# Layer normalisation with another VectorE instruction, and a new order of the first matrix products, in a two-layer attention and mixture-of-experts kernel on eight cores

## The chip, the cores and the metric

The kernel runs on all 8 cores of one Trainium2 chip. Each core has its own engines: TensorE (PE), VectorE (DVE), ScalarE (ACT), GpSimd (POOL) and SyncE (SP), which issues most transfers. The cores don't talk to each other: each takes 2 of the 16 sequences. The metric is the device time in microseconds of the slowest core; below, times are microseconds and, in the trace, counted from the first instruction of a core's span.

## What is computed

Reference, cut to what matters (x is 16 x 256 x 256, ctx the same, 16 heads of 16, 8 experts):

```python
def _layernorm(x):
    return (x - mean(x)) / sqrt(var(x) + 1e-5)

def _mha(xq, xk, xv, Wq, bq, Wk, bk, Wv, bv, Wo, bo, causal):
    q, k, v = xq @ Wq + bq, xk @ Wk + bk, xv @ Wv + bv      # per head
    scores = q @ k.T / 4                                    # masked if causal
    return concat(softmax(scores) @ v) @ Wo + bo

a = _layernorm(x)
h = _mha(a, a, a, ..1, causal=True)
x = x + _mha(h, ctx, ctx, ..2, causal=False)
# then: x + sum over the top 2 of 8 experts of w_e * (relu(_layernorm(x) @ W1_e + b1_e) @ W2_e + b2_e)
```

## The kernel before

Everything is fp32 by value. A product is made of three TensorE passes over operands split in a high and a low part (`HI`, `LO`, type fp32r): ScalarE writes the high part (a rounding copy), VectorE or GpSimd subtracts it from the raw value for the low part. So each weight and each activation has two instructions between its arrival (or its bank in PSUM) and the product that reads it. Each core has two sequences, 0 and 1, each with two attention layers, A (causal) and B; the four are "units" 0 to 3.

The order of the work is written out by hand. Every engine walks through the same ticks (`for tick in TICKS`, from -19 on). `JOBS_AT` lists the products of each tick in PE's order, `S_AT` and `T_AT` the ticks of the score products, `VALUES_AT` those of the weighted values, `SPLITS_AT` the splits of weights, `LOADS_AT` their loads. A pair such as `("k1", 1)` is a job: `xt` transposes the normalised input of a sequence, `k1`, `q1` and `v1` are the products for keys, queries and values of layer A (`k1` and `q1` in two halves a sequence, 0 and 1 for sequence 0), `fold` multiplies two weight matrices and `foldb` a bias vector with one of them, for layer B's queries. A job's result is taken out of its bank by ScalarE and VectorE (`evacuate`), at the same tick, or at the next if the job is in `LATE`, which holds k1-0, k1-1 and v1-0. The late jobs of the tick before go ahead of the tick's own.

Until the scores of the last unit are through, all jobs share three banks in turn (`banks_of_jobs`): a job waits until the result of the job three places before it has been taken out (`bank_free`, `read[...]`). Of sequence 0's jobs before, in order: xt-0, k1-0, k1-1, foldb, v1-0, q1-0, q1-1, xt-1, fold, k1-2, k1-3. So q1-0 waits for k1-1's bank.

The normalisation: `ln_stats` and `ln_variance` on VectorE, the power -0.5 on GpSimd (`root`, line 406), then `ln_normalise` (lines 621 to 625), twice for sequence 0 ahead of the ticks, for sequence 1 at the beginning of VectorE's tick -3 (`LN1_NORM`), ahead of that tick's evacuations; and once a sequence for the second layer norm. GpSimd's other early work are memsets of 128 x 2048 and 64 x 2048 for `stack_k` (`set_minus`, lines 412 to 418) and of `val` (lines 446, 447), in program order with `root`.

`keep_warm(n)` puts n products of zeros on PE: `WARM_UP` of them at the start, `WARM_AFTER[tick]` behind a tick's jobs. SyncE moves keys and queries into the stacked layouts that the scores read: `fill_keys` (line 346, six transfers of 128 KB, the last two behind the low part of k1) and `fill_queries` (line 362, four of 256 KB), in this order in its queue, one tick behind the last of their jobs. The scores of tick 0 (line 972) wait for all of the keys and the first of the queries. What the early part waits for on GpSimd and VectorE, in the code's words:

```python
dve.wait_ge(x_loaded[0], DMA_INC)
ln_stats(x_in[0], ln1)
ln_variance(ln1, 0)
ln_normalise(x_in[0], res2[0], ln1, 0)
dve.wait_ge(const_in, 2 * DMA_INC)
for n in range(EARLY_SPLITS):
    weight_low(n)
```

Of the kernel before, what the change touches and what calls it, by code (L numbers as in the profile page):

```python
# [31 lines left out]
ALU = mybir.AluOpType  # L32
# [3 lines left out]
P = 128  # L36
# [3 lines left out]
D = 256  # L40
# [35 lines left out]
S_START = (0, 9, 17, 25, 43, 53, 63, 71)  # L76
T_START = (13, 22, 30, 41, 58, 66, 75, 84)
BOTH_HALVES = (0, 1)
WARM_UP = 34
WARM_AFTER = {-19: 6, 3: 4, 4: 8, 5: 5, 6: 3}  # L80
S_AT = {start + i: 8 * m + i for m, start in enumerate(S_START) for i in range(HALF)}
T_AT = {start + i: 8 * m + i for m, start in enumerate(T_START) for i in range(HALF)}

JOBS_AT = {
# [85 lines left out]
def build(nc, x, ctxT, watt, w12, wg, bcol, brow, b2, const, out):  # L172
    ctx = ExitStack()
    with ctx:
        def sb(name, shape, dt):
            return ctx.enter_context(nc.sbuf_tensor(name, shape, dt))
# [51 lines left out]
        mv = sb("mv", [P, 2, 2], F32)  # L228
        rstd = sb("rstd", [P, 2], F32)
# [374 lines left out]
        def _(dve):  # L604
# [16 lines left out]
            def ln_normalise(src, dst, counter, q):  # L621
                dve.wait_ge(counter, LN_STEPS * q + 6)
                for t in range(2):
                    nc.vector.tensor_scalar(dst[:, t, :], src[:, t, :], mv[:, t, 0:1], rstd[:, t:t + 1],  # L624
                                            ALU.subtract, ALU.mult).then_inc(counter, 1)

            def row_max(g):
                m, h = g // 8, g % H
# [142 lines left out]
            for tick in TICKS:  # L771
                if tick in S_AT:
                    row_max(S_AT[tick])
                if LN1_NORM == tick:
                    ln_normalise(x_in[1], res2[1], ln1, 1)
                for q in range(B):
                    if LN2_VAR[q] == tick:
                        ln_variance(ln2, q)
                    if LN2_NORM[q] == tick:
                        ln_normalise(res2[q], x_in[q], ln2, q)  # L780
                for job in evacuations(tick):
                    evacuate(*job)
                if LN1_STATS == tick:
                    dve.wait_ge(x_loaded[1], DMA_INC)
                    ln_stats(x_in[1], ln1)
                    ln_variance(ln1, 1)
                for n in SPLITS_AT.get(tick - LOWS_LATER, ()):
                    if n not in POOL_SPLITS:
                        weight_low(n)

        @block.tensor
        def _(pe):
# [4 lines left out]
            def keep_warm(count):  # L797
                for _ in range(count):
                    nc.tensor.matmul(o_bank[:], zeros[:, 0:P], zeros, start=True, stop=True)  # L799

            keep_warm(WARM_UP)
            pe.wait_ge(const_in, 2 * DMA_INC)
# [207 lines left out]
            for tick in TICKS:  # L1010
# [11 lines left out]
                for each in jobs_at(tick):  # L1022
                    job(*each)
                keep_warm(WARM_AFTER.get(tick, 0))

# [52 lines left out]
```

## Time and profile before

| | us |
|---|---|
| median of 3 runs | 174.76 |
| lowest, highest | 173.78, 175.79 |
| the profiled execution | 175.21 |
| span of its slowest core (core 1) | 173.5 |
| spans of the eight cores | 168.6 to 173.5 |
| TensorE busy, core 1 | 158.2 (91%) |
| VectorE, ScalarE, GpSimd busy, core 1 | 110.0, 92.6, 75.0 |

The span is counted from the first to the last instruction of a core; the execution's own time is a little longer. Busy shares are means over stages of different kind, so the rows further down are from single stretches. In a row of an order in time, "x12" merges twelve instructions, the second number is the time that they cover, and square brackets hold the idle time ahead of them and what ended it. Records of pipelined matmuls overlap a little, so the distance between starts is shorter than the time covered.

### The profile page before, as it was taken

To read this page: it belongs to the slowest core of one execution; us is meant where nothing else is said; L and a number is where in the kernel's file an instruction comes from. 1 tells how busy PE (TensorE), PEld (TensorE's weight loads), DVE (VectorE), ACT (ScalarE), POOL (GpSimd) and SP (SyncE) were. 2 spreads that over 40 slices of the span, in tenths; PEclk is the share of its full clock that TensorE was granted. 3 is DMA by queue.
4 is the path that set the end of the run, shared out by engine and by line. 5 is a ranking of instruction groups with operands and counts; after the bars stand their busy time and mean duration, and the time that the engine had idled before them with its cause. 6 is when DMAs were issued, how large, how long until landed. Compare 5 with 4: busy or idle time off the path is not lost.

```text
span 173.5 us, 3475 instructions; the slowest of 8 cores (168.6 to 173.5 us)
## 1 busy us (share of the span) xinstructions
PE 158.2 (91%) x1248; PEld 136.9 (79%) x1248; DVE 110.0 (63%) x323; ACT 92.6 (53%) x184; POOL 75.0 (43%) x89
## 2 busy tenths in 40 slices
PE   6999189998897999998599999999999999999991
PEld 5788188987575788875596868688999999999991
DVE  0588944678989983899157977530575664743343
ACT  2035034281786789854276868579453445544530
POOL 8554980259689796632200000102522423463320
PEclk9999957999999999999569999999999999999999
DMA  4898425898545455789236000000000000010001
GB/s 108 233 260 256 138 64 84 216 262 204 146 127 128 141 149 137 164 143 297 70 79 158 10 2 4 2 2 4 0 0 0 4 2 4 7 53 4 0 0 60
DMA packets 15708, 16.15 MB, mean 93 GB/s; under 512 B 1515, under 2 KB 14539, under 8 KB 15691
## 3 DMA queue, kind: packets, MB, share of 16 engines
q1 hardware_dynamic: 15611, 15.86, 36.0%
q8 instruction: 10, 0.16, 0.4%
q14 instruction: 7, 0.06, 0.1%
q10 hardware_dynamic: 80, 0.07, 0.1%
HBM read 7.98 MB, written 0.52 MB: 49 GB/s over the span
## 4 chain that ended last, share of the span: by engine, by line
PE 79%; DVE 9%; DMA 5%; ACT 2%; POOL 1%; issue 1%; ACTq 1%; DVEq 0%; POOLq 0%; SPq 0%
PE g_bank L809 21%; PE s_bank L809 10%; PE s_bank L972 10%; PE o_bank L799 9%; PE t_bank L985 9%; PE o_bank L1006 8%; PE g_bank L817 6%; DMA stack_q<-mrow 3%; DVE res L624 3%; DMA stack_q<-staging_q 2%; PE g_bank L927 2%; PE g_bank L952 1%; PE g_bank L933 1%; DVE w_down L607 1%; DVE s_bank L643 1%
## 5 line engine op out<-in xcount | busy, mean ns | idle before, releaser
L500 ACT ACTIVATE prob<-t_bank 128x384 f32<-128x384 f32 (+1 forms) x64 | 32.9, 543 | 10.7 <-PE t_bank L985 9.3
L972 PE MATMUL s_bank<-stack_k,stack_q 128*128 128x256 f32 x128 | 29.3, 314 | 2.4 <-DVE mx L643 1.2
L985 PE MATMUL t_bank<-stack_q,stack_k 128*128 128x256 f32 x128 | 26.6, 298 | 2.7 <-DMA stack_q<-mrow 2.7
L972 PEld LDWEIGHTS s_bank<-stack_k,stack_q 128*128 128x128 f32 x128 | 19.9, 193 | 8.4 <-issue 6.3
L985 PEld LDWEIGHTS t_bank<-stack_q,stack_k 128*128 128x128 f32 x128 | 19.9, 196 | 5.0 <-DMA stack_q<-mrow 3.1
L477 POOL TENSOR_TENSOR staging_q<-raw_own,staging_q 128x512 fp32r<-128x512 f32 x10 | 12.9, 1291 | 22.6 <-ACT staging_q L561 22.5
L636 DVE TENSOR_REDUCE mx<-s_bank 128x2 f32<-128x512 f32 x32 | 20.7, 685 | 2.3 <-PE s_bank L972 1.8
L799 PE MATMUL o_bank<-staging_q 128*128 128x512 f32 x60 | 17.8, 451 | 1.4 <-POOL staging_q L410 1.4
L809 PE MATMUL g_bank<-act_t,w_up 128*128 128x256 f32 x132 | 17.5, 283 | 0.0
L809 PEld LDWEIGHTS g_bank<-act_t,w_up 128*128 128x128 f32 x132 | 16.3, 188 | 0.7 <-issue 0.4
L406 POOL TENSOR_TENSOR rstd<-rstd,cst 128x2 f32<-128x2 f32 x4 | 3.1, 772 | 31.1 <-DVE rstd L619 29.3
L799 PEld LDWEIGHTS o_bank<-staging_q 128*128 128x128 f32 x60 | 12.9, 224 | 4.1 <-POOL staging_q L410 1.4
L817 PE MATMUL g_bank<-act_t,w_att 128*128 128x256 f32 x72 | 11.7, 310 | 4.3 <-DVE w_down L733 4.2
L1006 PE MATMUL o_bank<-prob,val 128*32 128x256 f32 (+1 forms) x256 | 15.4, 358 | 0.0
L472 POOL TENSOR_SCALAR_AFFINE_SELECT prob<-prob 128x256 f32<-128x256 f32 x32 | 13.7, 446 | 3.6 <-ACT prob L500 3.3
L643 DVE CUSTOM_DVE_ANT_0 s_bank<-s_bank,cst 128x256 f32<-128x256 f32 x32 | 14.9, 464 | 0.0
L817 PEld LDWEIGHTS g_bank<-act_t,w_att 128*128 128x128 f32 x72 | 10.4, 212 | 5.0 <-DVE w_down L733 4.4
L726 DVE SCALAR_TENSOR_TENSOR sums<-g_bank,wexp,sums 128x256 f32<-128x256 f32 x20 | 8.8, 479 | 8.1 <-PE g_bank L809 7.9
L578 ACT ACTIVATE staging_q<-g_bank,bias 128x512 fp32r<-128x512 f32 x8 | 5.4, 689 | 11.9 <-PE g_bank L817 8.4
L809 PE MATMUL g_bank<-w_down,staging_q 128*128 128x256 f32 x84 | 11.2, 282 | 0.0
L477 POOL TENSOR_TENSOR o_t<-x_in,o_t 128x512 fp32r<-128x512 f32 x5 | 6.4, 1285 | 10.2 <-ACT o_t L561 10.2
L640 DVE CUSTOM_DVE_ANT_0 s_bank<-s_bank,cst 128x128 f32<-128x128 f32 x32 | 9.7, 304 | 1.8 <-PE s_bank L972 1.6
(146 smaller groups left out, 297.8 us busy)
## 6 DMA issues: line engine op xcount, KB each, us to landing
stack_k<-w_down SPq DMA_DIRECT2D x24, 128.0 KB, 4.1
stack_q<-staging_q SPq DMA_DIRECT2D x8, 256.0 KB, 4.7
sums<-in_w SPq DMA_DIRECT2D x4, 512.0 KB, 5.3
raw_own<-in_w SPq DMA_DIRECT2D x4, 512.0 KB, 4.8
stack_q<-staging_q SPq DMA_DIRECT2D x16, 128.0 KB, 2.7
prob<-in_watt SPq DMA_DIRECT2D x3, 512.0 KB, 7.7
x_in<-in_x SPq DMA_DIRECT2D x2, 256.0 KB, 5.2
prob<-in_ctxT SPq DMA_DIRECT2D x1, 512.0 KB, 10.9
```

Of the source, the lines that this page charges most:

```text
L472: nc.gpsimd.affine_select(out=diagonal, in_=diagonal, compare_op=ALU.is_ge, fill=0.0, base=0, pattern=[[0, 2], [1, P]], channel_multiplier ...
L477: nc.gpsimd.tensor_tensor(hid[number % HIDDEN][:, LO], relu[number % HIDDEN][:], hid[number % HIDDEN][:, HI], ALU.subtract).then_inc(hid_l ...
L500: nc.scalar.activation(prob[:, h % HALF, low:], t_bank[n % 2][:, low:], ACT.Exp, scale=HD ** -0.5) \
L636: nc.vector.tensor_reduce(mx[q][:, :, col:col + 1], s[:, :].rearrange("p (c k) -> p c k", c=2), AX.X, ALU.max).then_inc(max_done, 1)
L640: nc.vector.tensor_tensor_reduce(out=s[:, 0:P], in0=s[:, 0:P], in1=cst[:, CAUSAL + P:CAUSAL + 2 * P], scale=1.0, scalar=-3e38, op0=ALU.add ...
L643: nc.vector.tensor_tensor_reduce(out=s[:, S:2 * S], in0=s[:, S:2 * S], in1=cst[:, CAUSAL:CAUSAL + 2 * P], scale=1.0, scalar=-3e38, op0=ALU ...
L799: nc.tensor.matmul(o_bank[:], zeros[:, 0:P], zeros, start=True, stop=True)
L809: last = nc.tensor.matmul(g[:, o * D:(o + 1) * D], still[:, a, c, o * P:(o + 1) * P], moving[:, b, c, :], start=(c == 0 and a == b), stop= ...
L817: last = nc.tensor.matmul(g[:, 0:S], weights[:, a, c, o * P:(o + 1) * P], data[:, b, c, :], start=(c == 0 and a == b), stop=(c == C2 - 1 a ...
L972: return nc.tensor.matmul(s_bank[g % 2][:, c * S:(c + 1) * S], stack_q[q][:, at(h), c * P:(c + 1) * P], stack_k[q][:, at(h), h % 2, :], st ...
L985: return nc.tensor.matmul(t_bank[n % 2][:, col:col + S], stack_k[u % B][:, at(h), h % 2, c * P:(c + 1) * P], stack_q[u % B][:, at(h), :], ...
L1006: last = nc.tensor.matmul(o_bank[32 * i:32 * i + 32, lo:base + S], val[q][:, c, h, :], src, start=(c == 0), stop=(c == 1), skip_group_chec ...
```

## The change

`ln_normalise` computes the same (x - mean) * rstd with `scalar_tensor_tensor`: the mean stays a scalar per partition, `rstd` becomes a second tensor input, one column repeated over the row. The queries q1-0 and q1-1 go ahead of the values v1-0, the three at tick -3; `foldb` moves from tick -4 to tick -2, behind the transposes xt-1. `WARM_UP` falls from 34 to 27, and 8 products of zeros come behind tick -3, that is behind the values. The jobs in turn are then xt-0, k1-0, k1-1, q1-0, q1-1, v1-0, xt-1, foldb, fold, k1-2, k1-3, and from k1-2 on each has the bank that it had.

```diff
-WARM_UP = 34
-WARM_AFTER = {-19: 6, 3: 4, 4: 8, 5: 5, 6: 3}
+WARM_UP = 27
+WARM_AFTER = {-19: 6, -3: 8, 3: 4, 4: 8, 5: 5, 6: 3}
...
-    -19: [("xt", 0)], -5: [("k1", 0)], -4: [("k1", 1), ("foldb", 0), ("v1", 0)], -3: [("q1", 0), ("q1", 1)],
-    -2: [("xt", 1), ("fold", 0), ("k1", 2)], -1: [("k1", 3)], 1: [("q1", 2)], 2: [("q1", 3)], 3: [("v1", 1)],
+    -19: [("xt", 0)], -5: [("k1", 0)], -4: [("k1", 1)], -3: [("q1", 0), ("q1", 1), ("v1", 0)],
+    -2: [("xt", 1), ("foldb", 0), ("fold", 0), ("k1", 2)], -1: [("k1", 3)], 1: [("q1", 2)], 2: [("q1", 3)], 3: [("v1", 1)],
...
             def ln_normalise(src, dst, counter, q):
                 dve.wait_ge(counter, LN_STEPS * q + 6)
                 for t in range(2):
-                    nc.vector.tensor_scalar(dst[:, t, :], src[:, t, :], mv[:, t, 0:1], rstd[:, t:t + 1],
-                                            ALU.subtract, ALU.mult).then_inc(counter, 1)
+                    nc.vector.scalar_tensor_tensor(out=dst[:, t, :], in0=src[:, t, :], scalar=mv[:, t, 0:1],
+                                                   in1=rstd[:, t:t + 1].to_broadcast([P, D]), op0=ALU.subtract,
+                                                   op1=ALU.mult).then_inc(counter, 1)
```

## Rows read from the trace of the kernel before

**Rows 1.** Spans and mean granted TensorE clock of two of the cores.

```profile
core 1: 173.5 us, clock 0.961
core 2: 168.6 us, clock 0.995
```

**Rows 2.** Chain of work that ended last, core 1: start, us, what.

```profile
1.38 10.84 PE o_bank L799 x34
...
17.25 4.63 DVE res L624 x2
...
26.57 3.80 DMA stack_q<-staging_q
...
79.35 5.12 DMA stack_q<-mrow
```

**Rows 3.** PE in order of time, core 1: start, us, what.

```profile
14.16 1.67 PE L817 MATMUL g_bank<-act_t,w_att 128*128 128x256 f32 x12
15.66 0.95 PE L885 MATMUL g_bank<-bias,prob 128*128 128x1 f32 x8
16.47 1.65 PE L809 MATMUL g_bank<-w_att,act_t 128*128 128x256 f32 x12
22.32 2.93 PE L817 MATMUL g_bank<-act_t,w_att 128*128 128x256 f32 x12 [4.20 <-DVE w_down L733]
...
25.90 2.90 PE L879 MATMUL g_bank<-prob 128*128 128x256 f32 x8
28.45 1.77 PE L817 MATMUL g_bank<-act_t,w_att 128*128 128x256 f32 x12
30.50 0.71 PE L972 MATMUL s_bank<-stack_k,stack_q 128*128 128x256 f32 x4 [0.29 <-DMA stack_q<-staging_q]
```

**Rows 4.** Window 20 to 25, core 1: length, busy (x instructions), clock, DMA share, GB/s.

```profile
20.00:25.00 5.00, 2.68 (x12) 2.68 (x13) 3.20 (x5) 0.69 (x1) 4.88 (x3) 0.61 0.28 73
```

**Rows 5.** VectorE in order of time, core 1.

```profile
7.44 3.77 DVE L624 TENSOR_SCALAR res<-x_in,mv,rstd 128x256 f32<-128x256 f32 x2 [1.89 <-POOL rstd L406]
...
15.88 0.48 DVE L733 SCALAR_TENSOR_TENSOR w_down<-g_bank,bias,w_down 128x256 fp32r<-128x256 f32 x1
...
16.73 5.15 DVE L624 TENSOR_SCALAR res<-x_in,mv,rstd 128x256 f32<-128x256 f32 x2
21.80 0.47 DVE L733 SCALAR_TENSOR_TENSOR w_down<-g_bank,bias,w_down 128x256 fp32r<-128x256 f32 x1
```

**Rows 6.** GpSimd in order of time, core 1.

```profile
9.22 1.83 POOL L416 MEMSET stack_k<- 64x2048 f32 x1
15.31 1.00 POOL L406 TENSOR_TENSOR rstd<-rstd,cst 128x2 f32<-128x2 f32 x1 [4.25 <-DVE rstd L619]
...
21.79 1.83 POOL L414 MEMSET stack_k<- 128x2048 f32 x1
```

**Rows 7.** Line 624 in the second layer norm: duration in ns, min/median/max.

```profile
L624 DVE TENSOR_SCALAR x_in<-res,mv,rstd x4: 405/410/414, 112.2 to 138.7; 128x256 f32<-128x256 f32 x4
```

**Rows 8.** Line 682, a tensor_tensor whose `rden` is repeated: ns min/median/max.

```profile
L682 DVE TENSOR_TENSOR o_tok<-g_bank,rden x8: 424/425/427, 58.1 to 129.8; 128x256 f32<-128x256 f32 x8
```

**Rows 9.** Line 607 (min/median/max ns), and GpSimd in order of time at 52.6.

```profile
L607 DVE TENSOR_TENSOR w_att<-prob,w_att x3: 673/679/683, 11.1 to 15.1; 128x512 fp32r<-128x512 f32 x3
L607 DVE TENSOR_TENSOR w_down<-sums,w_down x1: 1766/1766/1766, 52.7 to 52.7; 128x512 fp32r<-128x512 f32 x1
...
52.63 1.28 POOL L465 TENSOR_TENSOR w_up<-sums,w_up 128x512 fp32r<-128x512 f32 x1
```

**Rows 10.** Line 799 (zeros), those in 9 to 12: first and last start.

```profile
L799 PE MATMUL o_bank<-staging_q x15: 389/389/395, 8.6 to 11.8; 128*128 128x512 f32 x15
```

**Rows 11.** ScalarE in order of time, core 1: high parts of weights 0, 1.

```profile
8.91 1.15 ACT L489 ACTIVATE w_att<-prob 128x512 fp32r<-128x512 f32 x2 [6.82 <-DMA prob<-in_watt]
```

**Rows 12.** PE in order of time, core 2: the fold.

```profile
24.33 1.99 PE L879 MATMUL g_bank<-prob 128*128 128x256 f32 x8 [0.15 <-DVE staging_q L733]
```

**Rows 13.** SyncE's queue in order of time, core 1: six key transfers, sequence 1.

```profile
31.43 4.13 SPq L346 DMA_DIRECT2D stack_k<-w_down  x6
```

## The prediction

> **What bounds the kernel now.** I read the cores first [rows 1]: core 1 is the slowest with 173.5 us, core 2 needs 168.6. The profiled execution took 175.21 us, so 1.7 us lie outside the span; the median shown is 174.76, 0.45 below it. Then the chain of work that ended last [rows 2]. It is TensorE (PE) nearly everywhere, beginning with 34 matmuls on zeros that end at 12.22. The reader is to see where it leaves PE: for the two instructions that normalise sequence 1 on VectorE (4.63 of the chain), for the query transfer at 26.57 (3.80, so it lands at 30.37), and much later for the row-maxima transfer at 79.35 (5.12).
>
> PE's order in time [rows 3] shows what the first of these does. Keys k1-0 and k1-1 run from 14.16, the bias product from 15.66, the values (12 matmuls) behind it, and then PE stands 4.20 us for VectorE's `w_down` of line 733, that is for the low part of k1-1, which frees the bank of q1-0. The 12 query matmuls then take 2.93 where the 12 key matmuls took 1.67. A window says why [rows 4]: granted clock 0.61 in 20 to 25, so part of it at the level of 1.2 GHz, after PE had idled. First scores: 30.50.
>
> VectorE's order [rows 5] shows two pairs of line 624: 3.77 us from 7.44, 5.15 us from 16.73; only then the low part of k1-1 at 21.80. GpSimd [rows 6] fills tiles with constants all that time. The first pair ends at 11.2, just behind the memset that ends at 11.05; the second at 21.9, just behind the one before 21.79. In the second layer, without memsets beside it, line 624 takes 0.41 each, the same shape [rows 7]. So 2.95 us of the first pair and 4.33 of the second are waiting for GpSimd, not arithmetic.
>
> **The change, part by part** (core 1, us from the span's start).
>
> *Line 624 as scalar_tensor_tensor.* It reads and writes the same tensors as before, and `rstd` as a second SBUF tensor, repeated along the row. Cost without contention: the same operation on 256 columns with one input in PSUM takes 0.47 to 0.48 [rows 5]; a tensor_tensor of as many columns whose second operand is repeated from SBUF takes 0.42 [rows 8], so no price of the repeat is to be seen. I take 0.48, so 0.96 a pair. Is it held by a memset? The scalar_tensor_tensor of line 733 at 21.80 ran 0.47 beside the memset of 21.79 [rows 5, 6]; its inputs are one PSUM and one SBUF tensor. With two SBUF inputs there is one shown case of being held: a tensor_tensor of line 607 took 1.77 instead of 0.68 while GpSimd ran a subtraction, which reads SBUF, from 52.63 to 53.91 [rows 9]. No row has two SBUF inputs beside a memset, which only writes. What held line 624 must be something that a memset uses and the op of line 733 (one SBUF input, one SBUF output) does not. Bounds: 0.42 each (free) and 1.9 to 3.3 each (held as now). I take free, since the one hold shown is against a reader and plain writing is shown not to clash; the other end is a rival. The Trainium skill, SBUF — State Buffer, "Who interferes with whom", says that an op with two SBUF inputs contends with a GpSimd instruction that reads SBUF, not with one that only writes; by that the pair costs 0.96 as taken, and the hold of rows 9 agrees.
>
> The Trainium skill, Vector Engine (DVE) Microarchitecture Reference, "Points that are easy to get wrong", says that this op with two SBUF sources that aren't bf16 runs at half rate. The nearest rows, 0.48 and 0.42, have one SBUF source; the two-source subtraction of 512 columns takes 0.68 [rows 9], which is full rate for that op. As an estimate by that page, about 0.27 more each would make the second pair 0.5 later and the result 0.5 longer.
>
> *27 zeros instead of 34.* Late ones start every 3.2/14 = 0.23 [rows 10], so seven are 1.6: PE is free at 10.6. The first normalisation now ends at 7.44 + 0.96 = 8.4. ScalarE's splits end at 10.06 [rows 11], VectorE's two low parts (0.68 each) by 10.8, so the transposes start at 10.6 and everything up to the key products moves by 1.6: k1-0 starts at 12.55, k1-1 ends at 14.05. If the low parts came no earlier than now (11.13 to 12.4), 0.7 of this would be lost.
>
> *Bias product and values behind the queries.* The bias product (0.81 to the next start) leaves its place and comes back later: nothing in sum. q1-0 takes the bank of the transposes, long free, q1-1 that of k1-0, whose low part ends at 15.88 + 0.48 - 1.6 = 14.76. So both run 14.05 to 15.55 without waiting for k1-1; six matmuls are 0.75 [rows 3]. The power on GpSimd ended at 16.31 [rows 6], now 14.7; the normalisation runs 14.8 to 15.75, k1-1's low part to 16.15, and the values, now waiting for its bank, start at 16.15: 0.6 idle in place of 4.20. Values 1.5, to 17.65. On VectorE the query lows follow at 16.6 and 17.0, ahead of the values' bias.
>
> *Eight zeros behind the values:* 8 x 0.23 = 1.85, to 19.5. They cover xt-1's inputs, and PE stays at the 2.4 GHz level. Then xt-1 0.45, bias product 0.8 (its load was there at 15.66), fold 1.65 at full clock (core 2 shows 1.99 busy [rows 12], and on core 1 the next start comes 0.35 before the end of those 2.90 [rows 3]), k1-2 and k1-3 1.5: sum 4.4, to 23.9. k1-2 needs the low part of xt-1, which ends 0.6 + 0.7 after it, at 21.3, under bias and fold.
>
> *The queues.* SyncE issues six key transfers from when k1-1's high part is there (14.95), in 4.13 [rows 13], to 19.1; the last two need its low part (16.15), no wait. The queries follow; the first lands 3.80 later [rows 2] at 22.9. The remaining pairs and weight load 3 are behind them as now. So the scores start at 23.95, bound by PE with 1 us to spare, instead of 30.50.
>
> **Sum,** by what lies between starts on PE now [rows 3] and then. k1-0 and k1-1: 1.5 both times. Bias product: 0.8 both times. Values and the idle time behind or ahead of them: 5.85 (16.47 to 22.32), then 1.5 + 0.6; saved 3.75. Queries and xt-1: 3.58 (22.32 to 25.90), then 1.5 + 0.45; saved 1.65. Fold: 2.55, then 1.65; saved 0.9. k1-2, k1-3 and the 0.3 of waiting for `stack_q`: 2.05, then 1.5; saved 0.55. Zeros: 1.85 more. That is 5.0, and 1.6 from the seven zeros ahead: 6.6, as against 6.55 for 30.50 - 23.95; I take 6.5. Behind tick 0 nothing is edited but the second layer's four ops, +0.07 each, beside PE's continuous work there, so I shift the rest: 173.5 - 6.5 = 167.0 span, 168.7 with the 1.7 outside. By the median, 174.76 - 6.5 = 168.3. I say 168.5.
>
> **Rivals.**
> 1. *The new op is held by memsets too* (slower). For: no row excludes it. Against: the two cases above. The first pair ends at 11.2 again, so PE gains 0.95 there in place of 1.6. GpSimd's memsets are 0.95 earlier as well, and the second pair ends at 20.9; queries are already done, but the values start at 21.35 after 4.9 us of idling, at half clock: values 2.9, eight zeros 3.2, xt-1 0.5, bias 0.8, fold 1.65 and keys 1.5 give 31.9 for the scores: 1.4 later, 176.2, up to 178 if the clock stays down longer. It decides from a second pair that ends later than about 19.8. The Trainium skill, GPSIMD Engine Reference, "Key points", names DVE instructions with two SBUF inputs as contending, without telling reads from writes; the time of this case would follow.
> 2. *Key and query transfers wait behind the loads.* They are issued 1.7 us earlier, into loads still moving: if they moved only from 20 on, when the share has fallen to 0.28 [rows 4], queries land at 20 + 4.1 + 3.8 = 27.9 and 2.6 are saved: 172.
> 3. *The late stall goes or grows.* Core 1's chain goes through the transfer at 79.35 for 5.12 [rows 2], and its mean clock is 0.961 where core 2, 4.9 us shorter, has 0.995 [rows 1]; the early idling is on both. If the shift lets the slow cores escape it, up to 4 more are saved: 164.5. If the transfer comes later still, as much is lost of the 6.5. Nothing in the change touches it, so it's an accident of loads.
> 4. *The gain at the head is absorbed behind tick 0* by a wait that doesn't shift, as for a weight. For: weights still stream in there. Against: their loads and splits hang on the same ticks, and load 3 waits in the queue behind the queries, which move too.
>
> **Numbers.** Forecast 0.72 (167 to 170.5); rival 1 0.12; rival 2 with 4, 0.09 (170.5 to 174); rival 3 0.07. The range 165 to 172 leaves out rival 1, part of 2 and the far end of 3. Faster by over 1% (about what a measurement can tell from no change): 0.86; within 1%: 0.08, the near end of rival 1 and the far end of 4; slower 0.06.
>
> **What would show it.** Line 624 in the first 20 us: four times near 0.48 (0.75 by the half-rate rule; 1.9 to 3.3 by rival 1). PE idle ahead of the values about 0.6, and granted clock 1.0 from 20 to 30. First scores near 24; if they wait for `stack_q`, rival 2. The stretch from first scores to the end of the span 143.0 as now; if shorter by 3 or more, rival 3, if longer, rival 4. The prediction is wrong if the second pair of line 624 takes over 2 us, or if the slowest core's first scores are later than 26.

## The result and the profile after

| | before | changed |
|---|---|---|
| median, us | 174.45 (4 runs) | 168.64 (4 runs) |
| lowest to highest | 173.78 to 175.79 | 168.32 to 169.21 |
| ratio, 95% interval | | 0.966 (0.960 to 0.973) |
| profiled execution, its slowest span | 175.21, 173.5 (core 1) | 168.70, 167.0 (core 2) |

The kernel is 5.8 us faster; 168.5 was forecast. In some executions, of the kernel before too (186.15 and 187.16 us), some cores show a mean granted clock of about 0.83 and take 10 us or more longer; the ratios leave these out, and some others that lie about 1% or more above the fastest, and `order_only` below, all six of whose executions were of this kind, has no time.

The spans of the cores of the changed kernel (span, mean granted clock), against [rows 1]:

```profile
core 0: 164.8 us, clock 0.996
core 1: 162.7 us, clock 1.000
core 2: 167.0 us, clock 0.989
```

Core 1 has become one of the fastest; core 2 ends last. Three of the pieces that matter from the chain of work that ended last, core 2, against [rows 2] (start, us, what):

```profile
1.38 8.69 PE o_bank L800 x27
...
14.21 0.86 DVE res L624 x2
...
72.38 6.23 DMA stack_k<-w_down
```

The normalisation has fallen from 4.63 to 0.86 on the chain, the first query transfer has left it, and a late transfer is still on it, 6.23 us long. VectorE in order of time, core 2, against [rows 5], and GpSimd's beside it, against [rows 6]:

```profile
7.64 0.88 DVE L624 SCALAR_TENSOR_TENSOR res<-x_in,mv,rstd 128x256 f32<-128x256 f32 x2 [2.26 <-POOL rstd L406]
...
13.72 0.49 DVE L734 SCALAR_TENSOR_TENSOR w_down<-g_bank,bias,w_down 128x256 fp32r<-128x256 f32 x1
14.20 0.88 DVE L624 SCALAR_TENSOR_TENSOR res<-x_in,mv,rstd 128x256 f32<-128x256 f32 x2
14.99 0.48 DVE L734 SCALAR_TENSOR_TENSOR w_down<-g_bank,bias,w_down 128x256 fp32r<-128x256 f32 x1
```

```profile
7.55 1.82 POOL L414 MEMSET stack_k<- 128x2048 f32 x1
9.43 1.80 POOL L416 MEMSET stack_k<- 64x2048 f32 x1
13.16 1.00 POOL L406 TENSOR_TENSOR rstd<-rstd,cst 128x2 f32<-128x2 f32 x1 [1.93 <-DVE rstd L619]
14.11 0.96 POOL L446 MEMSET val<- 128x1024 f32 x1
```

Both pairs run inside a memset (7.55 to 9.37, 14.11 to 15.07) and are not held: 0.88 in place of 3.77 and 5.15. Line 624's own view, of this kernel, gives each instruction (ns, min/median/max):

```profile
L624 DVE SCALAR_TENSOR_TENSOR res<-x_in,mv,rstd x4: 476/480/485, 7.6 to 14.6; 128x256 f32<-128x256 f32 x4
L624 DVE SCALAR_TENSOR_TENSOR x_in<-res,mv,rstd x4: 479/482/486, 105.4 to 132.1; 128x256 f32<-128x256 f32 x4
```

So 0.48 beside a memset (line 624 in the first 15 us) and without one (the second layer norm, from 105 us): no sign of half rate. PE in order of time, core 2, against [rows 3], and one window, against [rows 4]:

```profile
12.02 3.22 PE L818 MATMUL g_bank<-act_t,w_att 128*128 128x256 f32 x24
15.53 1.67 PE L810 MATMUL g_bank<-w_att,act_t 128*128 128x256 f32 x12 [0.29 <-DVE w_down L734]
17.03 2.01 PE L800 MATMUL o_bank<-staging_q 128*128 128x512 f32 x8
18.89 0.60 PE L825 MATMUL g_bank<-cst,res 128*128 128x128 f32 x4
19.32 0.95 PE L886 MATMUL g_bank<-bias,prob 128*128 128x1 f32 x8
20.14 1.97 PE L880 MATMUL g_bank<-prob 128*128 128x256 f32 x8
21.76 1.77 PE L818 MATMUL g_bank<-act_t,w_att 128*128 128x256 f32 x12
23.36 0.64 PE L973 MATMUL s_bank<-stack_k,stack_q 128*128 128x256 f32 x4
```

```profile
20.00:25.00 5.00, 4.86 (x34) 4.48 (x34) 2.87 (x10) 2.61 (x5) 3.33 (x3) 1.00 0.93 212
```

Keys and queries are now 24 matmuls in one piece, PE idles 0.29 ahead of the values instead of 4.20 behind them, the granted clock is 1.00 (0.61 before), and the scores start at 23.36. The slowest cores compare so: 30.50 to 23.36 is 7.14 saved at the head; from there to the end of the span it is 143.6 us as against 143.0.

### The profile page after: what moved, and what is told of

Read it like the earlier page. It is cut to its first block, busy times and chain, and to the rows that moved or that the text cites. A ratio compares the mean times of both kernels' runs of the same rounds, so it can differ in the third digit from the quotient of the medians.

```text
span 167.0 us, 3477 instructions; the slowest of 8 cores (162.6 to 167.0 us)
## 1 busy us (share of the span) xinstructions
PE 154.9 (93%) x1249; PEld 133.7 (80%) x1249; DVE 103.3 (62%) x323; ACT 92.5 (55%) x184; POOL 75.0 (45%) x89
## 4 chain that ended last, share of the span: by engine, by line
PE 79%; DVE 6%; DMA 4%; ACT 3%; issue 2%; SPq 2%; ACTq 1%; POOL 0%; DVEq 0%; POOLq 0%
PE g_bank L810 23%; PE s_bank L810 11%; PE o_bank L800 10%; PE t_bank L986 8%; PE s_bank L973 7%; PE o_bank L1007 7%; DMA stack_k<-w_down 4%; PE g_bank L818 4%; PE g_bank L928 2%; SPq L346 2%; ACT prob L500 1%; DVE w_down L734 1%; ACT w_down L578 1%; DVE s_bank L644 1%; PE g_bank L880 1%
## 5 line engine op out<-in xcount | busy, mean ns | idle before, releaser
L973 PE MATMUL s_bank<-stack_k,stack_q 128*128 128x256 f32 x128 | 28.6, 308 | 2.2 <-DVE mx L644 1.2
L973 PEld LDWEIGHTS s_bank<-stack_k,stack_q 128*128 128x128 f32 x128 | 19.4, 188 | 8.0 <-issue 5.8
L986 PEld LDWEIGHTS t_bank<-stack_q,stack_k 128*128 128x128 f32 x128 | 19.4, 191 | 6.0 <-ACT prob L500 3.4
L477 POOL TENSOR_TENSOR staging_q<-raw_own,staging_q 128x512 fp32r<-128x512 f32 x10 | 13.0, 1296 | 22.8 <-ACT staging_q L561 22.7
L1007 PEld LDWEIGHTS o_bank<-prob,val 128*32 128x32 f32 x256 | 6.7, 109 | 5.0 <-issue 0.2
L556 ACT ACTIVATE raw_own<-g_bank,bias 128x256 f32<-128x256 f32 x14 | 5.9, 471 | 8.3 <-PE g_bank L810 8.3
L818 PE MATMUL g_bank<-act_t,w_att 128*128 128x256 f32 x72 | 10.3, 287 | 0.1
```

Source lines behind the costliest of these rows:

```text
L477: nc.gpsimd.tensor_tensor(hid[number % HIDDEN][:, LO], relu[number % HIDDEN][:], hid[number % HIDDEN][:, HI], ALU.subtract).then_inc(hid_l ...
L818: last = nc.tensor.matmul(g[:, 0:S], weights[:, a, c, o * P:(o + 1) * P], data[:, b, c, :], start=(c == 0 and a == b), stop=(c == C2 - 1 a ...
L973: return nc.tensor.matmul(s_bank[g % 2][:, c * S:(c + 1) * S], stack_q[q][:, at(h), c * P:(c + 1) * P], stack_k[q][:, at(h), h % 2, :], st ...
L986: return nc.tensor.matmul(t_bank[n % 2][:, col:col + S], stack_k[u % B][:, at(h), h % 2, c * P:(c + 1) * P], stack_q[u % B][:, at(h), :], ...
L1007: last = nc.tensor.matmul(o_bank[32 * i:32 * i + 32, lo:base + S], val[q][:, c, h, :], src, start=(c == 0), stop=(c == 1), skip_group_chec ...
```

## The experiments

The time of the slowest core mixes the head with what happens late, so for each run the start of the first scores is given as well, read from PE's order in time of each of the eight cores of the profiled execution. The us column has medians over all executions. Each ratio is against executions of the kernel before on the same chip and at the same time. These had medians of 174.13 (for op_only, op_and_27 and no_zeros), 175.03 (for op27_foldb, load_behind and load_split_behind, on another chip) and 174.86 (for the other four), so between these groups the us column is good to about 1 us.

| run | first scores: mean, latest | us | ratio (95%) |
|---|---|---|---|
| before | 29.9, 30.5 | 174.45 | 1 |
| changed | 23.6, 24.1 | 168.64 | 0.966 (0.960 to 0.973) |
| op_only | 25.6, 27.2 | 171.21 | 0.987 (0.980 to 0.993) |
| order_only | 31.0, 31.6 | none | |
| op_and_27 | 25.6, 29.3 | 170.88 | 0.983 (0.977 to 0.990) |
| op27_foldb | 23.0, 23.4 | 167.57 | 0.959 (0.951 to 0.968) |
| no_zeros | 23.2, 24.4 | 167.69 | 0.965 (0.958 to 0.972) |
| memsets_wait | 25.0, 25.6 | 170.79 | 0.977 (0.968 to 0.985) |
| load_behind | 23.7, 24.6 | 165.16 | 0.946 (0.941 to 0.952) |
| load_split_behind | 23.6, 24.4 | 165.95 | 0.949 (0.943 to 0.955) |
| best | 22.8, 24.0 | 165.08 | 0.950 (0.944 to 0.956) |
| no_zeros_load | 23.0, 24.4 | 165.31 | 0.947 (0.940 to 0.953) |
| before_load | 29.9, 30.6 | 171.38 | 0.985 (0.978 to 0.991) |

**What held line 624.** Three runs. The order without the operation:

```diff
-                    nc.vector.scalar_tensor_tensor(...)
+                    nc.vector.tensor_scalar(dst[:, t, :], src[:, t, :], mv[:, t, 0:1], rstd[:, t:t + 1],
+                                            ALU.subtract, ALU.mult).then_inc(counter, 1)
```

> The changed kernel with tensor_scalar put back in line 624: new order, 27 zeros ahead and 8 behind. Theory A: pairs of line 624 at 3.8 and 5.1 us again, PE idles 4 to 5 us ahead of the values, a clock at 1.2 GHz behind it for the values and the eight zeros; scores at 30 to 32, time 174 to 177. Theory B (order gains): scores by 27, time under 171.

Whether the edit has a part in the low clocks is open. The cores with a mean clock over 0.95 took 168.7 to 175.3. VectorE and PE in order of time, core 5, whose clock is 1.00 from 25 to 30 and low only later:

```profile
15.04 5.54 DVE L624 TENSOR_SCALAR res<-x_in,mv,rstd 128x256 f32<-128x256 f32 x2
20.50 0.47 DVE L733 SCALAR_TENSOR_TENSOR w_down<-g_bank,bias,w_down 128x256 fp32r<-128x256 f32 x1
```

```profile
12.86 3.23 PE L817 MATMUL g_bank<-act_t,w_att 128*128 128x256 f32 x24
21.02 2.93 PE L809 MATMUL g_bank<-w_att,act_t 128*128 128x256 f32 x12 [4.93 <-DVE w_down L733]
23.75 2.62 PE L799 MATMUL o_bank<-staging_q 128*128 128x512 f32 x8
```

The order alone moves the wait from the queries to the values. It is 4.93 on five of the eight cores, more than the 4.20 before, and 3.2 to 4.1 on the other three, where the first normalisation had already held PE for longer; cores 6 and 7, with mean clocks of 0.98 and 0.956, are among these. The scores start at 31.0 in the mean (31.2 on cores 6 and 7), 1.1 later than before. That is how rival 1 was worked out (31.9). Theory A's scores of 30 to 32 hold; its time could not be read.

The other way about, the instruction kept and GpSimd held back:

```diff
             root(ln1, 0)
+            pool.wait_ge(ln1, LN_STEPS)
             set_minus(0, 1)
             root(ln1, 1)
+            pool.wait_ge(ln1, 2 * LN_STEPS)
```

> The kernel before, with tensor_scalar kept in line 624, but GpSimd made to wait for the end of each normalisation before it goes on with its memsets. If the hold by running memsets is the whole of line 624's length: four times 0.41 us, and the time of the run with the operation alone, 170.5 to 172, since GpSimd's memsets are only 0.8 later each time. If tensor_scalar is slow there for another reason (transfers, ScalarE): still near 1.9 each, 174 or more.

```profile
L626 DVE TENSOR_SCALAR res<-x_in,mv,rstd x4: 403/406/411, 7.7 to 17.7; 128x256 f32<-128x256 f32 x4
```

(line 624 of the other kernels, its view on core 3, ns min/median/max). With no memset running, tensor_scalar takes 0.41 in the first 20 us as in [rows 7], on all eight cores, and the time is no longer than with the other instruction (170.79 and 171.21; the intervals of the ratios overlap). So the memsets were the whole of its extra length, and the instruction is only one way out.

Is the new instruction free of GpSimd, or only of its memsets?

```diff
-            nc.gpsimd.memset(val[0][:], 1.0).then_inc(val_set[0], 1)
+            nc.gpsimd.tensor_scalar(val[0][:].rearrange("p t (a h) e -> p (t a) (h e)", a=2),
+                                    cst[:, 0:256].rearrange("p (o n) -> p o n", o=1).to_broadcast([P, 4, 256]),
+                                    0.0, 1.0, ALU.mult, ALU.add).then_inc(val_set[0], 1)
```

> The changed kernel with GpSimd's memset of val 0 (it runs beside the second normalisation) replaced by a tensor_scalar that reads a constant tile and writes the same ones (x 0 + 1): a GpSimd instruction of about 1 us that reads SBUF. If scalar_tensor_tensor with two SBUF inputs is held by readers and not by writers, the first of the second pair of line 624 takes 1.2 to 1.6 us instead of 0.48, or GpSimd's instruction starts later by one of them. If nothing holds it, all four stay at 0.48.

VectorE and GpSimd in order of time, core 7:

```profile
14.90 1.65 DVE L626 SCALAR_TENSOR_TENSOR res<-x_in,mv,rstd 128x256 f32<-128x256 f32 x2
16.48 0.47 DVE L736 SCALAR_TENSOR_TENSOR w_down<-g_bank,bias,w_down 128x256 fp32r<-128x256 f32 x1
```

```profile
14.84 1.04 POOL L446 TENSOR_SCALAR val<-cst 128x1024 f32<-128x1024 f32 x1
15.83 0.95 POOL L449 MEMSET val<- 128x1024 f32 x1
16.73 1.80 POOL L414 MEMSET stack_k<- 128x2048 f32 x1
```

The pair takes 1.65 instead of 0.88 when the GpSimd instruction beside it reads SBUF, 0.77 more, and the memset behind it doesn't hold the second. One of the four instructions takes 1.25 on every core, the others 0.48. There is a single execution, 170.08, so no time is drawn from it.

**What each part of the change brings.** The operation alone:

```diff
-                    nc.vector.tensor_scalar(...)
+                    nc.vector.scalar_tensor_tensor(...)
```

> The kernel before with line 624 as scalar_tensor_tensor and nothing else. Theory A (the hold by memsets was the cost, the order and the zeros are the rest): both pairs of line 624 at 0.96, PE's 4.20 us of idling gone, the PE path gives scores at about 23.3; but the last key transfers wait for k1-1's low part at about 18.1 and the queries' low parts at 20.6, so the first query lands near 24.7 and the scores start there: about 5.7 us before those of the kernel before, 1.4 behind the changed kernel's 23.36. Time 169 to 170.5. Theory B (the order is what gains): under 3 us gained, 171.5 or more.

Neither theory's numbers: 171.21, a saving of 2.9, and scores at 25.6 in the mean but 27.2 on core 0. On six of the eight cores PE waits 0.46 to 2.11 for the fold's load at the bias product, which theory A left out; on cores 5 and 7, which don't wait, the scores start at 23.62 and 24.96 (24.7 was expected). With the seven zeros taken away too:

```diff
-WARM_UP = 34
+WARM_UP = 27
```

> The kernel before with scalar_tensor_tensor and 27 zeros at the start, old order, no zeros behind. Theory A: everything up to the key products 1.6 earlier, so the key and query transfers too; scores at about 23.2 by the landing of the first query, time within 0.6 of the changed kernel's 168.6: then new order and eight zeros are worth nothing between them. Theory B (order and the eight zeros carry part): 170 or more.

170.88, in theory B's range; theory A of that run fell. The scores start at 25.6 in the mean, as with all 34 zeros. PE in order of time, core 5, its slowest, shows why:

```profile
12.68 1.65 PE L818 MATMUL g_bank<-act_t,w_att 128*128 128x256 f32 x12 [0.73 <-DVE act_t L666]
17.17 1.84 PE L886 MATMUL g_bank<-bias,prob 128*128 128x1 f32 x8 [2.84 <-DMA prob<-in_watt]
18.88 2.91 PE L810 MATMUL g_bank<-w_att,act_t 128*128 128x256 f32 x12
...
29.31 0.71 PE L973 MATMUL s_bank<-stack_k,stack_q 128*128 128x256 f32 x4 [1.54 <-DMA stack_q<-staging_q]
```

The bias product stands between the keys and the values and waits 2.84 us for the fold's load; PE idles, the clock falls (0.66 in 15 to 25), and the scores start at 29.31. Seven of its eight cores wait there, 0.5 to 2.84. Earlier key products only make the wait longer. The kernel before has this wait too, on cores 2, 5 and 7 (1.35, 0.25 and 2.04), though not on core 1, whose rows were read ahead of the change. It costs little there, since the wait for line 733 behind it is shorter by as much or more. Core 7 of the kernel before:

```profile
17.43 1.02 PE L885 MATMUL g_bank<-bias,prob 128*128 128x1 f32 x8 [2.04 <-DMA prob<-in_watt]
18.32 2.04 PE L809 MATMUL g_bank<-w_att,act_t 128*128 128x256 f32 x12
21.91 2.93 PE L817 MATMUL g_bank<-act_t,w_att 128*128 128x256 f32 x12 [1.55 <-DVE w_down L733]
```

So the third part was tried by itself:

```diff
-    -4: [("k1", 1), ("foldb", 0), ("v1", 0)]
+    -4: [("k1", 1), ("v1", 0)]
...
-    -2: [("xt", 1), ("fold", 0), ("k1", 2)]
+    -2: [("xt", 1), ("foldb", 0), ("fold", 0), ("k1", 2)]
```

> The kernel before with scalar_tensor_tensor, 27 zeros and only the bias product moved behind the second transposes; values still ahead of the queries, no zeros behind. Theory A (what was missing with the operation and 27 zeros alone is the fold's load, which lands late on some cores and made PE idle up to 2.84 us at the bias product): no wait at the bias product, slowest core's scores at 23.5 to 24.5, time 167.5 to 169.0, and the swap of queries and values is worth nothing. Theory B (queries ahead of values carries it): as with the operation and 27 zeros alone, 170.3 or more.

167.57, and all scores start between 22.5 and 23.4. The move of the bias product is worth 3.3 us by the medians once the other two are in, and 4 by the ratios (0.983 and 0.959, intervals apart). Theory A. What this kernel still lacks of the changed one is the swap of queries and values and the eight zeros; the zeros were taken from the changed kernel:

```diff
-WARM_AFTER = {-19: 6, -3: 8, 3: 4, 4: 8, 5: 5, 6: 3}
+WARM_AFTER = {-19: 6, 3: 4, 4: 8, 5: 5, 6: 3}
```

> The changed kernel without the eight zeros behind tick -3. Theory A (scores then wait for the query transfer): PE reaches them 1.85 us earlier, at 21.5, but the first query lands at about 22.5 to 22.8, so 0.5 to 0.9 is gained at the scores, PE idle there 1 us, clock stays at its upper level; time 167.8 to 168.3. Theory B (the zeros hold the clock): a window behind 23 with a granted clock under 0.9 and a time of 169.5 or more.

167.69 us, theory A's side. It differs from op27_foldb (167.57) only in the swap, which shows no gain; the pair further down, measured side by side, shows none either. The window of its slowest core 3 shows clock 1.00 without the zeros:

```profile
20.00:25.00 5.00, 3.30 (x24) 3.00 (x23) 1.40 (x5) 2.06 (x4) 4.05 (x3) 1.00 0.96 224
```

PE busy is 3.30 of 5 there: it waits 1.70 for `stack_q` and starts the scores at 24.26. The zeros fill a wait for a transfer. Their removal gives 0.4 at the scores in the mean; the 0.9 in the medians is not resolved (0.965 and 0.966), and with the late load moved (load_behind and no_zeros_load below) 165.16 stands against 165.31, so nothing is to be seen of the eight zeros in the time.

**The late stall.** The spans of the changed kernel differ by 4.4 us at nearly equal heads. On core 2 of the changed kernel, SyncE's queue and ScalarE in order of time:

```profile
66.72 0.54 SPq L316 DMA_DIRECT2D sums<-in_w  x1
67.35 0.50 SPq L316 DMA_DIRECT2D raw_own<-in_w  x1
68.72 4.25 SPq L346 DMA_DIRECT2D stack_k<-w_down  x6
```

```profile
78.69 0.63 ACT L489 ACTIVATE w_down<-sums 128x512 fp32r<-128x512 f32 x1 [4.16 <-DMA stack_k<-w_down]
79.22 0.58 ACT L500 ACTIVATE prob<-t_bank 128x512 f32<-128x512 f32 x1
```

ScalarE waits 4.16 us for the key transfers of the last unit, ahead of a weight's split, and the next exponential stands behind it. Two loads of 512 KB are issued just ahead of those transfers. On the eight cores the wait is 1.5 to 4.2, the longest on the slowest core. The row maxima, 8 KB in ScalarE's queue, land late too: on core 1 of the kernel before PE waits 2.28 for them. The chain of work that ended last passes through one of these two transfers on all eight cores of the kernel before (3.7 to 5.6 us) and on seven of the changed one (3.6 to 6.2). One load behind the keys:

```diff
-LOADS_AT = {-2: [3], 12: [4], 17: [5], 21: [6], 25: [7], 35: [8], 38: [9], 54: [10]}
+LOADS_AT = {-2: [3], 12: [4], 17: [5], 21: [6], 25: [7], 35: [8], 38: [9], 56: [10]}
```

> The changed kernel with the last weight load (load 10, 512 KB) issued behind the key transfers of the last unit instead of right ahead of them. Theory A (the cores differ by 4.4 us because on some the key transfers of the last unit land 6 us late behind 1 MB of loads, and ScalarE waits for them ahead of an exponential): the landing comes 1.5 to 2.5 earlier on the slow cores, slowest span 165 or less, time 166 to 167. Theory C (the landing is late for another reason): no change, 168.2 to 169.

165.16 us (165.03 to 165.30), spans 161.6 to 163.3, and ScalarE's wait 0.6 to 1.2 on all cores. SyncE's queue, core 0:

```profile
67.98 0.55 SPq L316 DMA_DIRECT2D sums<-in_w  x1
70.00 4.33 SPq L346 DMA_DIRECT2D stack_k<-w_down  x6
74.86 0.38 SPq L316 DMA_DIRECT2D raw_own<-in_w  x1
```

3.5 us by the medians for one number, more than theory A gave. On no core does the chain pass through either transfer any more. The split moved out of the exponentials' way as well:

```diff
-    34: [15], 38: [16, 17], 54: [18], 56: [19], 59: [20], 67: [21],
+    34: [15], 38: [16, 17], 54: [18], 60: [19], 62: [20], 67: [21],
```

> As the run with load 10 behind the key transfers, and ScalarE's split of weight 19 (which waits for those transfers) from tick 56 to 60, that of weight 20 from 59 to 62, so that the wait does not stand ahead of the exponentials of ticks 58 to 60. Theory A: ScalarE's wait of 4.2 us and PE's of 1.9 us on an exponential go; slowest span 164 or less, time 165 to 166.5. Theory C: no change against the run with load 10 alone.

165.95: nothing more to be had, as theory C has it. In load_behind PE waits for no transfer and no exponential between 68 and 90 on any core, so there was nothing left that the move could save. On the kernel before, the same load alone:

```diff
-38: [9], 54: [10]}
+38: [9], 56: [10]}
```

> The kernel before with nothing but load 10 moved behind the key transfers. Theory A (the late stall is separate from the head of the kernel): ScalarE's wait of 1.6 to 4.3 us on the keys falls to about 1, core-to-core spread falls from 5 us to about 2, time 170.5 to 171.5, a saving of 3 to 4 as in the changed kernel. If the stall hung on the head: 173.5 or more.

171.38, ScalarE's wait 0.3 to 1.2 (1.6 to 4.3 before), spans 167.4 to 169.6. The chain passes through neither transfer here either. The stall doesn't hang on the head; it was there before, and the change neither made nor took it. With the load moved in both kernels, load_behind is 6.2 us below before_load, and its scores start 6.1 earlier.

**Together.** The parts that were seen to pay:

```diff
 (op27_foldb)
-38: [9], 54: [10]}
+38: [9], 56: [10]}
```

> Two single findings together: scalar_tensor_tensor, 27 zeros and the bias product moved (values ahead of queries as before, no zeros behind), and load 10 behind the key transfers. If the two savings lie at different places they add: 168.6 - 0.9 (no eight zeros) - 3.4 (load) = 164.3; range 163.5 to 165.2. If the waits at the first scores are given back later, 165 to 165.5 as with the load alone.

165.08 (164.49 to 166.42), no faster than load_behind by the medians: the second of the two ways that were expected. Its scores start 0.9 earlier in the mean and its mean span is 161.8 as against 162.7, but in two of six executions one core ended at 164.6, and the slowest core is what counts. With queries ahead of values:

```diff
 (no_zeros)
-38: [9], 54: [10]}
+38: [9], 56: [10]}
```

> The changed kernel without the eight zeros and with load 10 behind the key transfers. It differs from the run before it only in the order of queries and values. If that order is worth nothing, the same time within 0.5: 164 to 165. If it gains: 163.5 or less.

165.31, 0.3 above the range that was expected, and level with best (0.947 and 0.950): no gain of the order of queries and values is to be seen. The stall is not gone everywhere here: on core 1, the slowest, ScalarE still waits 2.99 us for the key transfers, and the chain passes through them. load_behind, best and no_zeros_load all beat the changed kernel by 3.3 us or more.

## Why the prediction was right, and where not

- *Line 624, free of memsets, 0.48 each*: 476 to 487 ns on all cores, beside a memset and without. The Trainium skill, SBUF — State Buffer, "Who interferes with whom", says that an instruction with two SBUF inputs contends with a GpSimd instruction that reads SBUF and not with one that only writes it. The traces bear out both halves: the pair takes 0.88 beside a memset and 1.65 beside a reader. The Trainium skill, Vector Engine (DVE) Microarchitecture Reference, "Points that are easy to get wrong", says that this instruction with two SBUF sources that aren't bf16 runs at half rate. The traces don't show that: 0.48, not the 0.75 that was estimated from it.
- *Rival 1* is what order_only shows in its place, priced at 31.9 and measured at 31.0.
- *27 zeros save 1.6.* The keys start at 12.2 in the mean of the cores, 13.8 before: 1.6. On six cores of the changed kernel PE waited 0.4 to 1.3 us for the low part of xt-0, which stands on VectorE behind two low parts of weights; the latest keys start at 12.78 (core 4), 0.2 behind the 12.55 of the text, inside its bound of 0.7. With the bias product in its old place the seven zeros bring nothing at the scores (25.6 with and without them); what they bring once it has been moved was not run apart.
- *Values 0.6 idle*: 0.29. *Zeros 1.85*: 1.86. *xt-1, bias, fold and keys 4.4*: 4.47 (18.89 to 23.36). *Scores at 23.95*: 23.36 to 24.13.
- *The bias product's move, "nothing in sum"*: this is the step that failed: the move was costed at nothing. It was read from core 1, where the load was there at 15.66. On cores 2, 5 and 7 of the kernel before PE waited there for the fold's load, and with the operation and 27 zeros alone seven of eight did. The move is worth 3.3 us; the total came out because the sum let PE run from the keys on without that wait, which is just what the move provides. So the total is right and its division among the parts is not: the operation and the seven zeros alone bring 3.3 us.
- *Bound by PE with 1 us to spare ahead of the queries' landing*: with the zeros gone, the landing shows at 22.0 to 24.4, in the mean 0.4 ahead of the changed kernel's scores. That PE bounds the start holds on seven cores (core 7 waits 0.26 for `stack_q`); the 1 us to spare was too much.
- *The rest shifts*: 143.0 and 143.6 on the slowest cores. Rival 3 named the late stall, by one of its two transfers (the row maxima) and as an accident; the larger wait is ScalarE's, for the keys of the last unit. It has its cause in one load's place in the queue, and is there in both kernels. Part of core 1's low mean clock, which rival 3 laid to the stall, is from the head: in 20 to 25 the granted clock is 0.61 on core 1, where PE idled 4.20 in one piece, and 1.00 on core 2, where it idled 1.35 and later 2.62. The head saved 7.1 on the slowest cores and 6.3 in the mean of the scores' start, the medians show 5.8; that the stall hides the rest is likely, since 6.2 appear without it, but 0.4 us is not resolved.

## What to carry to other kernels

A slow elementwise instruction on VectorE should be compared with the same instruction elsewhere in the trace before its arithmetic is doubted: 1.9 against 0.41 us was a wait for GpSimd's memsets, and either another instruction or a wait on the other engine removes it. When a front is pulled forward, look on every core, not on the slowest alone, at the product whose load lands next; it is what will be waited for. And a transfer that the next stage waits for should not be queued behind a load that is read only later.

## What the runs showed of the hardware

- tensor_scalar, fp32, SBUF to SBUF, 256 columns: 0.41 us alone (memsets_wait, and the second layer norm), 1.0 to 3.6 beside running memsets of GpSimd and mostly 1.9 (kernel before, order_only); scalar_tensor_tensor with two SBUF inputs: 0.48 in both cases, and 0.77 more for the pair beside a GpSimd instruction that reads (pool_reads).
- PE idle for 4.9 us in front of the values (order_only, core 5): the next 12 matmuls took 2.93 instead of 1.67 us, and the granted clock was 0.50 in 20 to 25. Idle for 2.62 on core 2 of the kernel before: 1.69 and a clock of 1.00. Idle for 1.70 in no_zeros: 1.00 as well.
- The fold's load, 512 KB, was issued at 5.55 and landed 9.4 us later on core 1 of the kernel before (14.95), and at 5.93 and 11.1 us later on core 5 of op_and_27 (17.03). Within the kernel before, the wait for it is nothing on core 1 and 2.04 us on core 7.
